# Graph attention round: the third group of a block is summed in its own block instead of the next

### Which function is being tuned?

```python
h = jnp.einsum('ni,hio->hno', x, W)                     # 8 heads of 32
attn_src = jnp.einsum('hno,ho->hn', h, a_src[..., 0])
attn_dst = jnp.einsum('hno,ho->hn', h, a_dst[..., 0])
edge_attn = leaky_relu(attn_src[:, src] + attn_dst[:, dst], negative_slope=0.2)
edge_attn_exp = jnp.exp(edge_attn - jnp.max(edge_attn))
attn_sum = segment_sum(edge_attn_exp.T, dst, num_segments=N)
attn_norm = edge_attn_exp / (attn_sum[dst].T + 1e-10)
weighted_h = attn_norm[..., None] * h[:, src]
out = segment_sum(weighted_h.transpose(1, 0, 2), dst, num_segments=N)
...
return out.reshape(N, H * F_OUT) + x
```

### What does the change do?

The third group of a block is summed at the end of the block's own step on TensorE, and copied at the end of the block's own step on ScalarE. Its turn moves to the head of the next step, ahead of the product that spreads the maximum, and its add on VectorE moves ahead of the turned mask and the scalings.

```diff
 softmax (ScalarE)
-                if last:
-                    copy_group(0, last, len(last.sizes) - 1)
                 for q in range(BLOCK_GROUPS):
                     if blk and 0 < q < len(blk.sizes):
                         copy_group(0, blk, q - 1)
                 if nxt:
                     prepare(nxt)
+                if blk:
+                    copy_group(0, blk, len(blk.sizes) - 1)
...
 attend (TensorE)
                 def sum_scaled(q):
-                    if blk and q < len(blk.sizes) - 1:
+                    if blk and q < len(blk.sizes):
                         pe.wait_ge(scaled, blk.group + q + 1)
                         sum_group(0, blk, q)
...
-                if last and len(last.sizes) > 1:
-                    turn_group(0, last, len(last.sizes) - 2)
+                for q in range(max(0, len(last.sizes) - 2) if last else 0, len(last.sizes) if last else 0):
+                    turn_group(0, last, q)
...
-                if last:
-                    q = len(last.sizes) - 1
-                    pe.wait_ge(scaled, last.group + q + 1)
-                    sum_group(0, last, q)
...
                 sum_scaled(0)
                 if ahead:
                     pick(nxt, 0)
-                if last:
-                    turn_group(0, last, len(last.sizes) - 1)
                 for q in range(1, ahead):
                     pick(nxt, q)
                 sum_scaled(1)
                 for q in range(len(blk.sizes) - 2 if blk else 0):
                     turn_group(0, blk, q)
+                sum_scaled(2)
...
 attend (VectorE)
                 if last and len(last.sizes) > 1:
                     add_group(last, len(last.sizes) - 2)
+                if last:
+                    add_group(last, len(last.sizes) - 1)
                 if nxt:
                     turned_hot_rows(nxt)
...
                 if nxt:
                     hot_rows(nxt)
-                if last:
-                    add_group(last, len(last.sizes) - 1)
```

### What did one profiled run look like?

How to read it: one execution, slowest core, us unless ns; L and a number is a source line. 1 busy time by engine, 2 the same in 40 slices (tenths; PEclk the granted TensorE clock), 3 DMA queues, 4 the chain that set the end, 5 groups by cost and what they waited for, 6 DMA issues and landing times. The chain is left out here.

```text
span 6347.7 us, 103885 instructions
## 1 busy us (share of the span) xinstructions
PE 4780.8 (75%) x19579; PEld 2479.4 (39%) x19579; DVE 2983.7 (47%) x8410; ACT 1530.0 (24%) x5109; POOL 4533.0 (71%) x4756
## 2 busy tenths in 40 slices
PE   6577777777777777887878888886777777777776
PEld 5333333333333353444444444443333333333333
DVE  6566666666666664333333333334444444444443
ACT  3222222222222241111111111111222222222222
POOL 1477777777777747777777777776777777777775
PEclk9788888888888858888888888887888888888888
DMA  8444444444444464444444444443444444444443
GB/s 215 114 131 133 132 132 131 132 133 130 131 133 133 133 191 122 123 126 124 125 125 123 125 123 125 125 124 104 131 131 131 132 129 132 130 132 130 132 131 107
DMA packets 495258, 832.58 MB, mean 131 GB/s; under 512 B 170774, under 2 KB 334947, under 8 KB 495203
## 3 DMA queue, kind: packets, MB, share of 16 engines
q0 software_dynamic: 226480, 627.90, 34.8%
q1 hardware_dynamic: 224304, 165.11, 9.4%
q10 hardware_dynamic: 44418, 38.94, 2.0%
HBM read 773.37 MB, written 58.13 MB: 131 GB/s over the span
## 5 line engine op out<-in xcount | busy, mean ns | idle before, releaser
L692 POOL DMA_INDIRECT work<-table,idx x4689 | 4454.2, 950 | 1598.3 <-issue 1275.3
L1061 PE MATMUL wide<-work,hots 128*64 128x256 f32 (+1 forms) x9378 | 2931.7, 467 | 780.5 <-DMA work<-table,idx 558.7
L1061 PEld LDWEIGHTS wide<-work,hots 128*64 128x64 f32 x9378 | 1432.3, 164 | 2007.1 <-issue 1464.5
L1687 DVE TENSOR_TENSOR sums<-sums,wide 128x128 f32 x782 | 225.5, 288 | 2044.8 <-PE wide L1077 1903.1
L795 ACT ACTIVATE group_sums<-wide 64x256 f32<-64x256 f32 (+1 forms) x1173 | 444.6, 379 | 1930.7 <-PE wide L1066 1920.2
L1066 PE MATMUL wide<-heads 64*64 64x256 f32 (+1 forms) x2346 | 877.5, 459 | 0.0
L1674 DVE TENSOR_SCALAR hots<-wide,rel_cols,heads 128x64 f32<-128x64 f32 x3126 | 811.4, 334 | 95.2 <-DVE sums L1687 91.4
L1077 PE MATMUL wide<-ident,group_sums 64*128 64x64 f32 x2346 | 383.5, 244 | 129.8 <-ACT group_sums L795 107.3
L1066 PEld LDWEIGHTS wide<-heads 64*64 64x64 f32 x2346 | 248.0, 148 | 578.8 <-issue 578.8
L1503 DVE TENSOR_TENSOR work<-work,wide 128x1024 f32<-128x1024 f32 x391 | 465.4, 1218 | 9.7 <-ACT wide L821 1.6
L1077 PEld LDWEIGHTS wide<-ident,group_sums 64*128 64x128 f32 x2346 | 231.8, 137 | 428.1 <-issue 412.7
(11 more groups left out here) (204 smaller groups left out, 2934.8 us busy)
## 6 DMA issues: line engine op xcount, KB each, us to landing
heads<-table SPq DMA_DIRECT2D x1173, 64.0 KB
work<-table,idx POOLq DMA_INDIRECT x4689
heads<-rel_flat SPq DMA_DIRECT2D x130, 192.0 KB, 3.3
table<-work SPq DMA_DIRECT2D x48, 264.0 KB, 2.3
table<-heads ACTq DMA_DIRECT2D x129, 96.0 KB
heads<-table SPq DMA_DIRECT2D x129, 96.0 KB
out<-heads ACTq DMA_DIRECT2D x129, 96.0 KB
work<-in_x SPq DMA_DIRECT2D x48, 256.0 KB, 3.0
```

What stands on the lines that cost most here:

```text
L692: pool.indirect_dma_start(gathered(blk.slot, widths[r])[0:blk.rows, c, 0:row_widths[r]], None, tables[r], bass.IndirectOffsetOnAxis(ap=idx ...
L1061: mm = pe.matmul(banks[2 + half][0:WINDOW, 0:widths[r]], hot[blk.slot][0:rows, c * WINDOW:(c + 1) * WINDOW], gathered(blk.slot, widths[r]) ...
L1687: dve.tensor_tensor(win, win, new, ALU.add).then_inc(R[r]["added"], 1)
```

### What were the times without the change?

| what | value |
|---|---|
| time, median of three | 6348.65 us |
| profiled execution: its own time, its span | 6349.58 us, 6347.7 us |
| busy share PE, DVE, ACT, POOL | 75%, 47%, 24%, 71% |
| granted TensorE clock, mean of 500 to 2000 us | 0.83 |
| DMA share, 500 to 2000 us | 0.49 |
| gathers in all (L692, POOL) | 4689, 950 ns each |
| scaling of a group (L1503, DVE) | 1218 ns |
| copy of a group sum (L795, ACT) | 379 ns |
| one product of a turn (L1077, PE) | 244 ns |

### What was predicted before the run?

POOL's floor of 15.17 us a step and a TensorE loop of 15.2 us (4.0 us stretch, three sums, about 1.1 us picks and turn) gave, with jitter, 15.28 us, 20 us less in all: 6328 us, 8 in 10 between 6306 and 6374.

### Did it help?

The kernel now needs 3.3% more time.

The kernel takes 6563.31 us after the change (median of four runs, 6560.08 to 6567.74) against 6349.85 us before in the same comparison: a ratio of 1.0334, 95% interval 1.0321 to 1.0346. The profiled execution has a span of 6560.4 us.

What follows compares the result with a forecast made beforehand.

Steps and rivals of the forecast that it cites:

- POOL's wait: In the first round, POOL's wait for the third group's sum of the block before, 0.27 us a step, should vanish.
- POOL's floor: First-round step of twelve gathers bounded by POOL alone: 15.17 us, which over 131 steps would be 35 us less.
- a new loop: First-round path from third sum through copy, turn, maximum, scaling and next sums on TensorE: 15.2 us a step.
- From the end of the third sum to the next first sum: Stretch of copy 0.8, turn 0.4, add 0.8, turned mask 0.6 and first scaling 1.2 us; with gaps 4.0 us.
- the three sums of a step: TensorE's sums: the first slow after the idle stretch, 4.86 us, then two at the faster pace, 2.6 us each.
- a way to the other side: Strongest counter-case: clock stays low into the second sum, so the loop through TensorE takes 15.65 us, the kernel 6377 us.
- the wait for the rel_flat load before the mask: VectorE's wait ahead of the turned mask should go, as the load comes earlier; no size given.

### Why was the prediction wrong?

**Main cause.** The third sum had stood between the product of the maximum and the first scaled rows, where TensorE has nothing else to do. Moved to the end of the step, it leaves TensorE empty there, 3.5 us a step, and ahead of the next scaling now stand the third sum's copy, turn and add. After the empty stretch TensorE's granted clock is at half speed for the first sum of every step and for part of the second. Empty stretch and slow sums made a loop of 17.08 us a step against 15.44 us before; times 131 steps that is 215 us, the whole loss (6349.85 to 6563.31 us, 213.5 us). Two runs show it from either side. They were compared with the kernel before at 6362.41 us. With only the third add put back behind the scalings the empty stretch fell by 1.2 us, and the kernel took 6372.67 us. With only the empty stretch filled by seven products of no use, nothing else moved, the sums fell from 11.1 to 7.98 us a step and the kernel took 6319.68 us, 0.7% under the kernel before. A third run shows the moved sum without the moved turn and add: with only sum and copy moved, TensorE was empty for 2.8 us a step, the sums took 11.1 us, and the kernel took 6420.09 us. The moved sum is thus no loss by itself, but through the stretch that it leaves empty.

**That POOL's wait costs 0.27 us a step and POOL's floor is 15.17 us: right.** With the stretch filled by products of no use the step is 15.12 us and POOL waits for next to nothing but its own gap; the kernel was 43 us faster than before on the same chip (6362.41 us), where about 35 us had been forecast for that floor. (By busy and idle time the step before is 15.44 us and not 15.43; nothing hangs on it.)

**That a new loop arises through TensorE: right; that it takes 15.2 us: wrong.** This step failed, in two terms of its sum.

- From the end of the third sum to the next first sum 4.0 us were estimated, and 5.1 us measured (2024.56 to 2029.65 in the profile of the kernel after). Copy and turn ended as estimated, at 2025.34 and 2025.85. But the estimate let the third add begin right behind the turn; it began at 2026.94, 1.1 us later, since the second group's add came first on VectorE (0.66 us) and 0.58 us passed between the two adds.
- For the three sums of a step 10.06 us were taken, one slow and two at the faster pace, and 11.1 us measured on average. In the step read from the trace the first took 4.86 us, as taken, but the second still ran mostly at a granted clock of 0.57 and took 4.0 us instead of 2.6 us, from 2017.71 to 2021.72. The slow sum was read from a step of the kernel before, where the sum behind it took 3.0 us; behind the new empty stretch the low clock reached further.

The two misses make about 2.1 us; together with the rest they turn 15.2 us into about 17.1 us. The prediction had named a way to the other side, the low clock reaching into the second sum. Its direction was right, but its 15.65 us a step and 6377 us were too small: it allowed 0.45 us for the clock, without a working, where the second sum alone was 1.4 us longer, and it kept the 4.0 us. The outcome lay beyond the upper bound of 6374 us.

**That the wait for the rel_flat load before the mask would go: right.** The mask follows the add at 0.03 us (2027.64), where it had waited 0.82 us in one step of the kernel before. It gave nothing, as the third add and the gap ahead of it took 1.2 us in its place.

The Trainium skill, page "TensorE: Matmul & The Clock Gate", section "What's actually happening", says that a gate passes either half or all of the clock's pulses, by how busy the engine has been, and its section "HAM oscillation — how this bites in real kernels" that a loop with a gap in every step can pay the return to full clock in every step. The trace agrees: the first sum of every step from 500 to 2000 us runs at a granted clock of 0.50, the third sum of the step read above at 1.00, and the mean granted clock is 0.75 against 0.95 with the stretch filled.

### What carries over to other kernels?

When a piece of work is moved off a wait, ask what its engine will do in the place it leaves: here the third sum had both filled TensorE's wait for the exponentials and kept its clock from falling for longer, and the 0.27 us a step that POOL waited for it was the smaller price. Write the new loop out on every engine it crosses, with the in-order work that already stands there, and price matrix products by the state the engine is in when it reaches them, not by their duration in the old place. Where a stretch of TensorE can't be filled with work that is needed, work that is not needed can pay: 3.9 us of it a step took about 3.7% off the changed kernel, which left it 0.7% under the kernel before.

### What did the hardware show that was not expected?

The low clock outlasted the empty stretch: in one step of the kernel after TensorE was nearly always at work from 2012.13 on, and yet its granted clock was 0.50 in the first sum and 0.57 from 2017.71 to 2021.10, before it was 1.00 in the third.

Two adds in a row on VectorE, the second waiting for the first by a semaphore and with a window read from a register, stood 0.49 us apart on average (42.3 us in 87 steps of the kernel after), where the three short operations of an add took 0.67 us (2026.94 to 2027.61). Which of the two makes the gap no run isolates.

In the kernel after, the gather that POOL issued during VectorE's mask (2027.64 to 2028.26), at 2027.80, took 1.28 us, where its neighbours took 0.95 us. In the kernel before, three gathers issued during the mask took 1.06, 1.12 and 1.18 us (2000.20, 2015.30 and 2030.95).

```profile
2026.55 0.95 POOL L692 DMA_INDIRECT work<-table,idx  x1 [0.30 <-issue]
...
2027.80 1.28 POOL L692 DMA_INDIRECT work<-table,idx  x1 [0.30 <-issue]
...
2029.39 0.95 POOL L692 DMA_INDIRECT work<-table,idx  x1 [0.30 <-issue]
```

The Trainium skill, page "GPSIMD Engine Reference", section "Key points", says that GpSimd shares its SBUF interfaces with VectorE and contends with some of its instructions; the row agrees as to the time, but no run here isolates it.
